# Top-k attention: head sums by ScalarE over the 32 found values, one GpSimd power for deviations and sums

## What was changed

ScalarE takes the exponentials of the 32 found values of each head again, in place, and accumulates their sum by head. GpSimd raises two deviations (power -0.5) and four head sums (power -1) in one instruction of six columns, and multiplies the four inverses by the text mask. VectorE's sum and reciprocal go. The normalized x is written straight to U, so ScalarE's copy goes. The FiLM product moves one step later; the orders on GpSimd, ScalarE and TensorE change with it, and TensorE's tiles are unrolled. The scores are still made with the keys laid out by head.

```diff
-        if more(t, 1):
-            mask_scores(e, t + 1, o)
+        if t > 0 and more(t, 3):
+            add_eps(e, t + 3, o)
+            inverses(e, t, o)
+        elif t > 0:
+            last_inverses(e, t, o)
+        else:
+            first_rstd(e, 3, 1)
         if more(t, 3):
             norm(e, t + 3, o)
+        if t < route.PAIRS:
+            route.pool_pair(e, t)
+        if more(t, 1):
+            mask_scores(e, t + 1, o)
         if more(t, 2):
             e.wait_ge(v_full.sem, v_full.at(t + 1))
-            e.nop(nofuse=True)
             ctx_copy(t + 2, s)
-        if isinstance(t, int) and t < route.PAIRS:
-            route.pool_pair(e, t)
-        if more(t, 4):
-            rstd(e, t + 4, s)
-        if not (isinstance(t, int) and t == 0):
-            modulate(e, t - 1, o)
+        if t > 1:
+            modulate(e, t - 2, s)
...
+    def inverses(e, t, s):
+
+        e.wait_ge(ln_ve_done.sem, ln_ve_done.at(t + 4))
+        e.wait_ge(sum_done.sem, sum_done.at(t))
+        nc.gpsimd.tensor_tensor(inv[:, s, :], raw[:, s, :], powers, ALU.pow).then_inc(inv_done.sem, 1)
+        mask_inverse(e, t - 1, s)
...
+    def mask_inverse(e, t, s):
+        e.wait_ge(inv_done.sem, inv_done.at(t + 5))
+        nc.gpsimd.tensor_scalar(rec[:, s, :], inv[:, s, 2:], tmask[:, t:t + 1], None, ALU.mult).then_inc(r_done.sem, 1)
...
-        head_sums(e, t, s)
-
-    def head_sums(e, t, s):
-        V = nc.vector
-        e.wait_ge(sel_done.sem, sel_done.at(t + 1))
-        V.tensor_reduce(sums[:, s, :], EX[:, s, :, :], AX.X, ALU.add).then_inc(n_step.sem, 1)
-        e.wait_ge(n_step.sem, n_step.at(2 * t + 1))
-        V.reciprocal(rec[:, s, :], sums[:, s, :]).then_inc(n_step.sem, 1)
...
+    def act_sums(e, t, s):
+
+        e.wait_ge(tk.sem, tk.at(16 * t + 16))
+        if not (isinstance(t, int) and t < 2):
+            e.wait_ge(inv_done.sem, inv_done.at(t + 3))
+        for h in range(H):
+            found = m8[:, s, h, :, :].rearrange("p r n -> p (r n)")
+            last = nc.scalar.activation(found, found, ACT.Exp,
+                                        bias=nm[:, s, h:h + 1], scale=SCALE, accum_out=raw[:, s, 2 + h:3 + h])
+        last.then_inc(sum_done.sem, 1)
...
     def act_step(e, t, s):
...
+        if chosen:
+            act_sums(e, t - 1, o)
+        if more(t, 2):
+            e.wait_ge(xt_full.sem, xt_full.at(t + 3))
+            nc.scalar.copy(k.xnT[:, s, 0:P], ps[:, 0, 0:P]).then_inc(xt_laid.sem, 1)
+            act_keys(e, t + 2, s)
+        if not (isinstance(t, int) and t < 2):
+            act_film(e, t - 2, s)
         if more(t, 1):
             act_scores(e, t + 1, o)
...
-        if more(t, 3):
-            act_keep_u(e, t + 3, o)
```

More of the change, by code:

```diff
@@ L1445, in attention_ssm @@
     EX = cv.f32(2, H, CTX)
-    m8 = cv.f32(4, H, 8)
-    nm, sums, rec = cv.f32(2, H), cv.f32(2, H), cv.f32(2, H)
+    m8 = cv.f32(2, H, 4, 8)
+    nm, rec = cv.f32(2, H), cv.f32(2, H)
+    powers, raw, inv = cv.f32(2 + H), cv.f32(2, 2 + H), cv.f32(2, 2 + H)
     vs = cv.f32(2, 2, D)
@@ L1450, in attention_ssm @@
     cT = cv.f32(2, P)
-    F = cv.f32(2, 2 * D)
+    F = k.xn[:, :, 2:, :].rearrange("p s j d -> p s (j d)")
     cg = cv.f32(2, P)
@@ L1459, in attention_ssm @@
     prep_p, prep_t, prep_tt = sem("prepared_pool", 1), sem("text_mask_turned", 1), sem("text_mask_laid", 1)
-    ln_sems = [sem("ln_" + n) for n in ("stats", "mv", "veps", "rstd", "out")]
-    ln_stats_done, ln_mv_done, ln_ve_done, ln_rstd_done, ln_out_done = ln_sems
+    ln_stats_done, ln_mv_done, ln_ve_done, ln_out_done = (sem("ln_" + n) for n in ("stats", "mv", "veps", "out"))
     b_out = sem("ln2_out")
-    u_kept, c_laid = sem("u_kept"), sem("ctx_tile")
+    c_laid = sem("ctx_tile")
     xt_full, xt_laid, q_full, q_laid, k_full, k_laid = (sem(n) for n in ("xT_full", "xT_laid", "q_full", "q_laid", "k_full", "k_laid"))
@@ L1466, in attention_ssm @@
     tk = sem("top", 16 * TILES)
-    e_done, sel_done, n_step, a_done = sem("exp"), sem("selected"), sem("norm_step", 2 * TILES), sem("attn")
+    e_done, sel_done, sum_done, inv_done, a_done = sem("exp"), sem("selected"), sem("head_sums"), sem("inverses", TILES + 4), sem("attn")
     r_done = sem("recip_masked")
@@ L1524, in ctx_copy, with add_eps @@
         nc.gpsimd.tensor_copy(cg[:, s, :], k.ctxT[:, bass.ts(t, P)]).then_inc(c_laid.sem, 1)
-    def rstd(e, t, s):
-        two, rs = k.veps[:, 0, 2 * s:2 * s + 2], k.rstd[:, 0, 2 * s:2 * s + 2]
+    def add_eps(e, t, s):
         e.wait_ge(ln_mv_done.sem, ln_mv_done.at(t + 1))
-        nc.gpsimd.tensor_tensor(two, k.mv[:, 0, s, 1:2].to_broadcast([P, 2]), k.eps2[:], ALU.add).then_inc(ln_ve_done.sem, 1)
+        nc.gpsimd.tensor_tensor(raw[:, s, 0:2], k.mv[:, 0, s, 1:2].to_broadcast([P, 2]), k.eps2[:], ALU.add).then_inc(ln_ve_done.sem, 1)
@@ L1531, in rstd, with first_rstd @@
+    def first_rstd(e, t, s):
+        add_eps(e, t, s)
         e.wait_ge(ln_ve_done.sem, ln_ve_done.at(t + 1))
-        nc.gpsimd.tensor_tensor(rs, two, k.half[:, 0:2], ALU.pow).then_inc(ln_rstd_done.sem, 1)
-    def norm(e, t, s):
[L1536 to L1539, removed]
-        e.nop(nofuse=True)
-        nc.gpsimd.tensor_scalar(k.xn[:, s, 0, :], k.x[:, t, :], k.mv[:, 0, s, 0:1], k.rstd[:, 0, 2 * s:2 * s + 1],
+        nc.gpsimd.tensor_tensor(inv[:, s, 0:2], raw[:, s, 0:2], powers[:, 0:2], ALU.pow).then_inc(inv_done.sem, 1)
@@ new lines, in inverses, with last_inverses @@
+    def inverses(e, t, s):
[3 more added lines that the diff above has]
+        mask_inverse(e, t - 1, s)
+    def last_inverses(e, t, s):
+        e.wait_ge(sum_done.sem, sum_done.at(t))
+        nc.gpsimd.tensor_tensor(inv[:, s, 2:], raw[:, s, 2:], powers[:, 2:], ALU.pow).then_inc(inv_done.sem, 1)
+        mask_inverse(e, t - 1, s)
@@ L1542, in norm @@
+    def mask_inverse(e, t, s):
+        e.wait_ge(inv_done.sem, inv_done.at(t + 5))
+        nc.gpsimd.tensor_scalar(rec[:, s, :], inv[:, s, 2:], tmask[:, t:t + 1], None, ALU.mult).then_inc(r_done.sem, 1)
+    def norm(e, t, s):
+        e.wait_ge(inv_done.sem, inv_done.at(t + 1))
+        nc.gpsimd.tensor_scalar(U[:, t, :], k.x[:, t, :], k.mv[:, 0, s, 0:1], inv[:, s, 0:1],
                                 ALU.subtract, ALU.mult).then_inc(ln_out_done.sem, 1)
-        nc.gpsimd.tensor_scalar(XS[:, t, :], k.x[:, t, :], k.mv[:, 0, s, 0:1], k.rstd[:, 0, 2 * s + 1:2 * s + 2],
+        nc.gpsimd.tensor_scalar(XS[:, t, :], k.x[:, t, :], k.mv[:, 0, s, 0:1], inv[:, s, 1:2],
@@ L1558, in negate_max @@
         e.nop(nofuse=True)
-        nc.gpsimd.tensor_scalar(nm[:, s, :], m8[:, 0, :, 0], -SCALE, None, ALU.mult).then_inc(nm_done.sem, 1)
+        nc.gpsimd.tensor_scalar(nm[:, s, :], m8[:, s, :, 0, 0], -SCALE, None, ALU.mult).then_inc(nm_done.sem, 1)
     def mask_scores(e, t, s):
@@ L1569, in pool_step @@
         negate_max(e, t, s)
+        if t > 0 and more(t, 3):
[5 more added lines that the diff above has]
+            first_rstd(e, 3, 1)
+        if more(t, 3):
+            norm(e, t + 3, o)
+        if t < route.PAIRS:
+            route.pool_pair(e, t)
         if more(t, 1):
             mask_scores(e, t + 1, o)
-        if more(t, 3):
-            norm(e, t + 3, o)
         if more(t, 2):
             e.wait_ge(v_full.sem, v_full.at(t + 1))
-            e.nop(nofuse=True)
             ctx_copy(t + 2, s)
-        if isinstance(t, int) and t < route.PAIRS:
-            route.pool_pair(e, t)
-        if more(t, 4):
-            rstd(e, t + 4, s)
-        if not (isinstance(t, int) and t == 0):
-            modulate(e, t - 1, o)
+        if t > 1:
+            modulate(e, t - 2, s)
     def tail_sum(e, engine, g, step, done, n):
@@ L1599, in pool @@
             ctx_copy(t, t)
[L1600 to L1603, removed]
+        for t in range(3):
+            first_rstd(e, t, t % 2)
+            norm(e, t, t % 2)
         mask_scores(e, 0, 0)
@@ L1606, in pool @@
             pool_step(e, t, t % 2)
+        last_inverses(e, TILES, 1)
+        modulate(e, TILES - 2, 0)
         modulate(e, TILES - 1, 1)
@@ L1627, in pool @@
         e.wait_ge(f_laid.sem, f_laid.at(TILES))
-        e.wait_ge(u_kept.sem, u_kept.at(TILES))
+        e.wait_ge(ln_out_done.sem, ln_out_done.at(TILES))
         for g in range(GROUPS):
@@ L1631, in pool @@
         e.wait_ge(prep.sem, prep.at(9))
-        e.wait_ge(ln_out_done.sem, ln_out_done.at(TILES))
         for g in range(4):
@@ L1658, in dve_prep @@
         V.tensor_scalar(mb.rearrange("p t j -> p (t j)"), mask8, -1.0, -MASKED, ALU.add, ALU.mult).then_inc(prep_p.sem, 1)
+        V.memset(powers[:, 0:2], -0.5)
+        V.memset(powers[:, 2:], -1.0)
         V.memset(wk[DC:P, :], 0.0)
@@ L1701, in topk_round @@
                 e.nop(nofuse=True)
+            if r == 0 and half == 0 and not (isinstance(t, int) and t < 2):
+                e.wait_ge(sum_done.sem, sum_done.at(t - 1))
+                e.nop(nofuse=True)
             for h in (2 * half, 2 * half + 1):
-                ins = V.max(m8[:, r, h, :], src[:, s, h, :])
```

(53 more changed lines are left out.)

## What the kernel has to compute

```python
scores = jnp.einsum('bthd,bghd->bhtg', Q, K) / np.sqrt(DH)
scores = jnp.where(vision_mask[:, None, None, :], scores, -jnp.inf)
topv, topi = jax.lax.top_k(scores, K_TOP)              # K_TOP = 32
probs = jax.nn.softmax(topv, axis=-1)
attn = jnp.zeros_like(scores).at[bi, hi, ti, topi].set(probs)
V = x_vision @ Wv
c_t = jnp.einsum('btg,bgd->btd', attn.mean(axis=1), V) * text_mask[..., None]
x = layernorm(x_text, g_norm_in, b_norm_in)
scale_in, shift_in = jnp.split(c_t @ W_film_in + b_film_in, 2, axis=-1)
x = x * (1.0 + mod_gate * scale_in) + mod_gate * shift_in
```

## Baseline

| | |
|---|---|
| median of three runs | 1443.75 us (1441.04 to 1445.06) |
| profiled execution, its span | 1442.74 us, 1441.0 us |
| busy in the span: TensorE, VectorE, ScalarE, GpSimd | 1302.8, 1073.8, 900.9, 692.7 us |
| busy from 463.2 to 574.5 us: VectorE, ScalarE, GpSimd | 107.87, 88.76, 97.46 us |
| busy from 574.5 to 685.0 us: VectorE, ScalarE, GpSimd | 105.47, 87.65, 64.19 us |

### Profiler output for the unedited kernel

One profiled execution on the slowest core, in us unless ns is written; L12 is line 12 of the kernel. 1 busy time (PEld: TensorE's weight loads), 2 busy tenths in 40 slices (PEclk: granted clock), 3 DMA queues, 4 the chain that ended last, 5 costly groups with the idle time before them and its releaser, 6 DMA issues.

```text
span 1441.0 us, 48806 instructions
## 1 busy us (share of the span) xinstructions
PE 1302.8 (90%) x17517; PEld 1002.8 (70%) x17517; DVE 1073.8 (75%) x4453; ACT 900.9 (63%) x1997; POOL 692.7 (48%) x1233
## 2 busy tenths in 40 slices
PE   6999999999866888888788899989999999999997
PEld 5788888888645444444555667677777777788885
DVE  5887888887452999999989544358899998766664
ACT  5666666566435877887133455545888898756553
POOL 3655555567463988664576221123334333433330
PEclk9999999999878999999999999989999999999999
DMA  8050000000443002600200100000000000000000
GB/s 197 3 131 0 0 0 1 3 26 15 127 148 112 20 19 70 132 0 1 68 4 1 39 0 0 0 1 2 3 1 0 1 3 3 2 10 7 7 16 23
DMA packets 67151, 43.14 MB, mean 30 GB/s; under 512 B 24746, under 2 KB 63492, under 8 KB 66884
## 3 DMA queue, kind: packets, MB, share of 16 engines
q1 hardware_dynamic: 58628, 33.97, 9.5%
q0 software_dynamic: 2048, 4.20, 0.9%
q10 hardware_dynamic: 6336, 3.15, 0.7%
HBM read 28.71 MB, written 12.58 MB: 29 GB/s over the span
## 4 chain that ended last, share of the span: by engine, by line
PE 36%; DVE 21%; ACT 7%; issue 6%; POOL 1%; SPq 1%; DMA 1%; DVEq 0%; ACTq 0%; POOLq 0%
DVE arena L1709 5%; PE ps L2332 4%; PE ps L2680 4%; DVE arena L1703 4%; PE ps L2323 4%; PE ps L2687 3%; PE ps L2761 3%; PE ps L2674 2%; PE ps L2741 2%; PE ps L2730 2%; PE ps L2749 2%; PE ps L2833 2%; DVE xn L682 1%; PE ps L2802 1%; ACT arena L2904 1%
## 5 line engine op out<-in xcount | busy, mean ns | idle before, releaser
L3193 POOL TENSOR_TENSOR arena<-arena 128x512 f32<-128x512 f32 x64 | 67.8, 1060 | 110.9 <-DVE arena L3115 110.9
L1709 DVE MATCH_REPLACE8 arena<-arena 128x64 f32<-128x64 f32 x512 | 101.8, 209 | 0.5 <-issue 0.2
L2185 DVE TENSOR_SCALAR_CACHE_REDUCE thr_hits<-thr_abs,thr_candidate 128x512 bf16<-128x512 f32 (+1 forms) x248 | 101.7, 475 | 0.0
L2680 PE MATMUL ps<-arena,toeplitz 96*128 96x128 f32 x512 | 72.2, 285 | 8.8 <-ACT arena L2914 6.0
L2332 PEld LDWEIGHTS ps<-arena,toeplitz 128*128 128x128 f32 x512 | 63.4, 192 | 21.8 <-issue 12.2
L1703 DVE MAX8 arena<-arena 128x8 f32<-128x64 f32 x512 | 76.1, 212 | 2.7 <-issue 1.9
L2405 ACT ACTIVATE toeplitz<-ps,arena 128x512 f32<-128x512 f32 x64 | 42.3, 685 | 56.8 <-PE ps L2323 56.7
L620 POOL TENSOR_TENSOR arena<-arena 128x1024 f32<-128x1024 f32 x32 | 61.4, 1919 | 31.0 <-DVE arena L561 31.0
L542 DVE TENSOR_REDUCE arena<-ps 128x16 f32<-128x1024 f32 x32 | 39.1, 1222 | 49.3 <-PE ps L361 49.2
L2680 PEld LDWEIGHTS ps<-arena,toeplitz 96*128 96x128 f32 x512 | 63.9, 196 | 14.4 <-issue 8.4
L390 PEld LDWEIGHTS ps<-arena 128*64 128x64 f32 x1024 | 60.3, 139 | 19.2 <-issue 11.0
(11 more groups left out here) (472 smaller groups left out, 4108.0 us busy)
## 6 DMA issues: line engine op xcount, KB each, us to landing
toeplitz<-ssm_toeplitz_scratch SPq DMA_DIRECT2D x2, 2048.0 KB, 17.7
arena<-L_ffn_packed SPq DMA_DIRECT2D x24, 128.5 KB, 3.3
toeplitz<-L_ffn_packed SPq DMA_DIRECT2D x24, 128.5 KB, 2.2
f_rows<-arena SPq DMA_DIRECT2D x2, 1536.0 KB, 9.5
f_outs<-arena ACTq DMA_DIRECT2D x12, 256.0 KB, 2.5
ssm_toeplitz_scratch<-ssm_padded_kernel SPq DMA_DIRECT2D x1, 2048.0 KB, 11.5
out<-x_res SPq DMA_DIRECT2D x8, 256.0 KB, 2.3
arena<-ctx SPq DMA_DIRECT2D x2, 768.0 KB, 6.0
```

The lines of the kernel that those rows point to most:

```text
L1709: ins = V.match_replace(W2[:, s, h, :], m8[:, r, h, :], src[:, s, h, :], TAKEN)
L2185: ins = V.tensor_scalar(self.hits[:, j, at:at + n], self.abs[:, at:at + n], self.cand[:, c:c + 1].bitcast(F32), 0.0, ALU.is_ge, ALU.add, a ...
L2680: last = T_.matmul(ps[:, 0, c * P:(c + 1) * P], weights[phase].k[0:DC, c * P:(c + 1) * P], cg[0:DC, s, :], start=True, stop=True)
L3193: G_.tensor_tensor(probs, probs, rc[:, s, :].unsqueeze(2).to_broadcast([P, heads, CTX]), ALU.mult).then_inc(s_prob.sem, 1)
```

## Measured

Slower: a run takes 1.2% more time than it did.

The changed kernel took 1462.27 us (median of four runs) against 1444.4: a ratio of 1.0125, with a 95% interval of 1.009 to 1.0159. The forecast was 1451, with 1459 as its upper end: the direction was right, but the loss was forecast at some 7 us and measured at 18.

What follows compares the result with a forecast made beforehand. VectorE and GpSimd were taken to have no slack in the early tiles, ScalarE to hold the late ones. Plus 10 early, minus 4 late and plus 1.5 drain gave about plus 7.5: 1451 us, 1439 to 1459 in 8 cases of 10.

Steps and rivals of the forecast that it cites:

- GpSimd sets the early steps: Tiles with gathers: GpSimd, without slack, gets the longer power and mask multiply; about 7.2 to 8.0 us, twelve tiles, plus 10.
- The estimate of 1.3 us for six columns: GpSimd's power growing from two columns to six: about 1.3 us, plus 0.6 over the 0.72 for two.
- the mask multiply: GpSimd's multiply by the mask: adds about 0.25 us, as its other multiply of four columns takes.
- VectorE waits for the mask that stands behind the gathers: Early tiles: the scores' mask now follows GpSimd's gathers, so VectorE waits for it; twelve tiles, plus 10 us.
- The late tiles: 19 tiles without gathers: GpSimd has room, VectorE could run 0.5 us shorter, ScalarE holds them near 6.3 us; minus 4.
- The drain: End of the loop: gains the longer power and the sums, plus 1.5 us.
- The strongest way to the other side: Accumulation nearly free: late tiles take VectorE's 5.9 us, minus 11, early ones lose only 5; 1439 us.

## Afterwards

### Why the prediction was right in direction and too small

The main cause of the loss is GpSimd's added work in the 13 steps with gathers. The power of six columns (1.37 us instead of 0.72) and the multiply by the text mask (0.31 us) fell on an engine that already ran with hardly a gap but the issue of gathers, and the step went from 7.38 to 8.36 us: 12.5 of the 17.7 us that the loop and its drain lost in the trace. The kernel before with only this work added took 1456.36 us, 12.6 more than without, and its early steps grew by 12.9 us.

- **GpSimd sets the early steps: right, a little small.** The forecast had about 7.2 to 8.0 us and twelve tiles, plus 10; it was 7.38 to 8.36 and 13 steps, plus 12.5. Its start of 7.2 was under its own reading of 7.33 us for one step. The estimate of 1.3 us for six columns, from 0.72 for two and 1.017 for four, was near the 1.37 measured; the mask multiply was put at 0.25 and took 0.31. TensorE's clock does not explain it: the clock granted over the 13 steps was 0.83 of full speed on the mean, against 0.96 in the kernel before, but TensorE has no piece of the chain of work that sets steps 3 to 12, and the four kernels with the long power had early steps of 8.36 to 8.54 us at means of 0.81 to 0.89, in no order of the clock.
- **VectorE waits for the mask that stands behind the gathers: the wait was there, its reason was not the place.** VectorE's search waited 19.1 us in all for the score mask. With the mask moved ahead of the gathers in the changed kernel the early step took 8.54 us and the kernel 1460.99: GpSimd's total sets the step.
- **The late tiles, forecast at minus 4: wrong.** They took 3.6 us more. This is the step that failed: ScalarE was to give up some 0.6 us of work and a wait of 0.9 us for the FiLM product, take on 1.0 to 1.5 us, and so hold the step near 6.3 us. The work was as sized: the sums cost 1.24 us a step. But the wait was not given up: the FiLM product moved a step away, and ScalarE now waits for the context product instead, 11.9 us over 15 copies, about 0.8 a step, where 12.0 us over 16 copies had gone to the FiLM product. With the wait kept, a step is 6.98 us, and VectorE, whose reduction and reciprocal are gone, stands idle some 0.9 us a step waiting for ScalarE's exponentials. The forecast also started too low: it counted 16 tiles in a window of 104 us, 6.5 each, but from step to step the kernel before took 6.78.
- **What sets the late step, and what stays open.** In the changed kernel the chain of work that ended last is, in the late steps, ScalarE's and TensorE's (46% and 33%; 44% and 33% with the inverses alone given to VectorE). With the sums back on VectorE it is VectorE's (64%), as it is with all the old arithmetic in the new orders (78%) and in the kernel before (61%). But the steps are hardly shorter then: 123.6 us with the sums back, and with all the old arithmetic 124.1 and, with the score mask ahead of the gathers too, 125.4, against 125.6 in the changed kernel and 122.0 before. So ScalarE sets the late step where it makes the sums, and without them VectorE's own step in the new orders is nearly as long. All six kernels with the new orders that were profiled lie at 123.6 to 125.8, the two with the old ones at 122.0 and 119.6. Which of the moved instructions keeps VectorE's step long was not separated, and single steps of 8.6 and 8.7 us occur in two of these traces, so that differences of 2 us here are no more than the spread.
- **The drain, forecast at plus 1.5: right in size**, at 1.6 us, but its reason is not shown: with all the old arithmetic in the new orders, and so without the longer power and ScalarE's sums, it was 1.5 us longer too (36.76 us).
- **A second cost that the forecast did not have.** With all the old arithmetic and only the new orders the kernel took 1454.34 us, its early step 7.96; moving the score mask back ahead of the gathers gave 1446.99 and 7.47. In the changed kernel GpSimd's longer step hides this cost, so the two do not add. It may also be why giving the inverses to VectorE, with GpSimd's old power, brought the early step only to 7.78 us and the kernel to 1453.79; that was not tried with the mask moved.

The sum missed by 10 us: 7.6 in the late tiles, whose sign was wrong, and 2.5 in the early ones. The strongest way to the other side, late tiles at VectorE's 5.9 us, had no chance while ScalarE's step was longer than VectorE's; VectorE's own work came to 6.07 us a late step.

### What to carry to other kernels

An engine that is 48% busy over the span, as GpSimd was here, can be full in one stage: before work is moved to it, add up its back-to-back step in that stage and take the step after as the sum. Read the length of a step from one mark to the next, not from a window divided by a count of tiles. A wait that a reorder takes away is a gain only if the chain behind it is shorter afterwards; follow that chain to the next wait and forecast with that. What looks like the order's fault on a full engine is tested by moving the instruction alone, and again with the load taken off. Where two engines' steps are nearly as long, taking work off one hands the step to the other: look at the chain in each run, and not only at the time.

### What the runs showed of the hardware

- GpSimd's power grows with its columns at nearly the same rate: 0.72 us for two, 1.017 for four, 1.36 to 1.37 for six, on 128 partitions. For a few columns it is no cheap place for a reciprocal: VectorE's of four columns took 0.17 to 0.18 us.
- An accumulating exponential on ScalarE comes with a second instruction that reads the accumulator, 0.19 us; a pair of 32 columns follows the next after 0.31 us, about what the exponential alone is recorded with.
- VectorE's instructions with two inputs in SBUF got longer beside GpSimd's arithmetic, and GpSimd's beside them. Two additions of gathered rows took 0.60 to 0.66 us in the kernel before and 1.10 beside the score mask, with the inverses given to VectorE; the mask took 0.72 us alone and 0.96 there. The Trainium skill, "SBUF — State Buffer", section "Who interferes with whom", says that a VectorE instruction with two SBUF inputs contends with a GpSimd instruction that reads SBUF; these rows agree.
- The selection of the found exponentials (128x256, two inputs) took 0.43 us beside a gather and up to 1.00 where the score mask followed the gather. It ended some 0.4 us after the mask's recorded start, whether it had begun 0.13, 0.30, 0.47 or 0.60 us before it. In the last two cases it should have been done by then, so an overlap of the two records does not explain it; what held it was not separated.
